# LN1 at the head of ScalarE's even slot, and ps_tv read out at that slot's end

### What is the reference?

```python
h = _layernorm(x) * (1 + ca) + sa                      # LN1
# attn: omega, zeta, F are projections of h (512 -> 64, 64, 128); per step
#   z_new = d_t * (S_t * z - DT * A_t * S_t * y);  y_new = d_t * (DT * S_t * z + S_t * y);  + F_t
# y = xs @ C.T + h @ D_mat.T
x = x + ga * _L0_attn_ref(h, ...)
h = _layernorm(x) * (1 + cb) + sb                      # LN2
xr = mu_r * h + (1 - mu_r) * h_prev                    # h_prev: the token before
xk = mu_k * h + (1 - mu_k) * h_prev
out = sigmoid(xr @ W_r) * (square(relu(xk @ W_k)) @ W_v)
x = x + gb * out
```

### What was edited?

ScalarE: sums1, squares1 (LN1's sums of x_in and of the squares) of chunk q + 3 go from behind softplus_parts of the even slot to its head, ahead of relu; normalise1 goes behind relu, ahead of shifted. GpSimd takes rstd1 ahead of rstd2. VectorE: output is split in read_out (reads ps_tv) and gated_out (the gate and the sum). An even unit is read out in its own slot's end, ahead of normalise2, rather than at the head of the next slot; residual there runs without recurrence steps beside it, and six steps taken in the odd slot are dropped, so that more of the recurrence is left for the next even slot.

```diff
--- before.py
+++ after.py
@@ -695,7 +695,12 @@
             for u in range(NUNIT):
                 q = u // 2
                 next_mix, next_cd, next_t1 = u + 1 < NUNIT, u + 2 < NUNIT, q + 3 < NCHUNK
+                if u % 2 == 0 and next_t1:
+                    sums1(q + 3)
+                    squares1(q + 3)
                 relu(u)
+                if u % 2 == 0 and next_t1:
+                    normalise1(q + 3)
                 if next_mix:
                     shifted(u + 1)
                 if u % 2 == 0:
@@ -711,15 +716,10 @@
                         mix_high(u + 1, 1)
                     if q + 2 < NCHUNK:
                         softplus_parts(q + 2)
-                    if next_t1:
-                        sums1(q + 3)
                     if q + 2 < NCHUNK:
                         squared_angle(q + 2)
                     if next_cd:
                         statistics2(u + 2)
-                    if next_t1:
-                        squares1(q + 3)
-                        normalise1(q + 3)
                 else:
                     if next_t1:
                         h_blocks(q + 3, (0, 1))
@@ -841,16 +841,19 @@
                                       ALU.add, ALU.mult).then_inc(s_xn2, 1)
                     yield

-            def output(u):
-
-                if u % UPB == 0:
-                    dve.wait_ge(s_gate_b, u // UPB * 16 + 16)
+            def read_out(u):
+
                 for i in range(TPU):
                     dve.wait_ge(s_v, u * TPU + i + 1)
                     dve.wait_ge(s_rt, u * TPU + TPU + i + 1)
                     dve.scalar_tensor_tensor(rt[:, i, :], rt[:, i, :], 1.0, ps_tv[:, i, :], ALU.add, ALU.mult)\
                        .then_inc(s_rv, 1)
                     yield
+
+            def gated_out(u):
+
+                if u % UPB == 0:
+                    dve.wait_ge(s_gate_b, u // UPB * 16 + 16)
                 for i in range(TPU):
                     dve.wait_ge(s_rv, u * TPU + TPU + i + 1)
                     dve.tensor_tensor(rt[:, i, :], rt[:, i, :], gate_b[:, :], ALU.mult).then_inc(s_rvg, 1)
@@ -1143,9 +1146,10 @@
                 next_mix, next_cd, next_t1 = u + 1 < NUNIT, u + 2 < NUNIT, q + 3 < NCHUNK
                 if s + 1 == UPB and next_mix:
                     new_columns(b + 1, tab_m, cur_m, s_cur_m)
-                if u:
-                    beside(rec, output(u - 1), 2)
                 if u % 2 == 0:
+                    if u:
+                        beside(rec, read_out(u - 1), 2)
+                        beside(rec, gated_out(u - 1), 2)
                     if next_mix:
                         beside(rec, mixes(u + 1), 1)
                     beside(rec, k_low(u), 2)
@@ -1160,13 +1164,15 @@
                         run(mix_low(u + 1, 1))
                     take(rec, 2)
                     if next_cd:
-                        beside(rec, residual(u + 2), 1)
-                        take(rec, 4)
+                        run(residual(u + 2))
+                        take(rec, 3)
+                    beside(rec, read_out(u), 2)
+                    if next_cd:
                         beside(rec, normalise2(u + 2), 1)
                 else:
                     if s // 2 + 3 == CPB and next_t1:
                         new_columns(b + 1, tab_h, cur_h, s_cur_h)
-                    take(rec, 6)
+                    beside(rec, gated_out(u - 1), 2)
                     if next_mix:
                         beside(rec, mixes(u + 1), 1)
                     if next_cd:
@@ -1180,7 +1186,8 @@
                         run(mix_low(u + 1, 1))
                     if next_cd:
                         beside(rec, normalise2(u + 2), 1)
-            run(output(NUNIT - 1))
+            run(read_out(NUNIT - 1))
+            run(gated_out(NUNIT - 1))


         @block.gpsimd
@@ -1222,10 +1229,10 @@

             for u in range(NUNIT):
                 q = u // 2
+                if u % 2 == 0 and q + 3 < NCHUNK:
+                    rstd1_of(q + 3)
                 if u + 2 < NUNIT:
                     rstd2_of(u + 2)
-                if u % 2 == 0 and q + 3 < NCHUNK:
-                    rstd1_of(q + 3)


 def kernel(**inputs):
```

### Where does the old version spend its time?

One profiled execution on the slowest core, in us unless ns is written; L12 is line 12 of the kernel. 1 busy time (PEld: TensorE's weight loads), 2 busy tenths in 40 slices (PEclk: granted clock), 3 DMA queues, 4 the chain that ended last, 5 costly groups with the idle time before them and its releaser, 6 DMA issues.

```text
span 1079.2 us, 14772 instructions
## 1 busy us (share of the span) xinstructions
PE 972.1 (90%) x4992; PEld 806.7 (75%) x4992; DVE 790.1 (73%) x2137; ACT 765.8 (71%) x1599; POOL 83.6 (8%) x123
## 2 busy tenths in 40 slices
PE   4856979899898989989898998989899898999997
PEld 1335768788687878868787886878788787887886
DVE  1477787695868868596886958688685967869663
ACT  6768867768777776877677687777768776764551
POOL 1350010100100010010100001010100101001000
PEclk9978989999899999999899998999999998999999
DMA  7551012020211202121120212112021211102001
GB/s 255 207 156 48 12 44 75 13 78 27 79 49 46 82 15 65 40 78 41 39 88 1 79 50 79 39 40 78 1 78 49 79 49 40 40 5 67 28 20 39
DMA packets 35259, 64.77 MB, mean 60 GB/s; under 512 B 3688, under 2 KB 4328, under 8 KB 35184
## 3 DMA queue, kind: packets, MB, share of 16 engines
q1 hardware_dynamic: 35184, 63.84, 17.6%
HBM read 47.02 MB, written 16.81 MB: 59 GB/s over the span
## 4 chain that ended last, share of the span: by engine, by line
PE 50%; ACT 28%; DVE 13%; issue 5%; DMA 2%; POOL 1%; SPq 1%; DVEq 0%; ACTq 0%
PE ps_kr L302 20%; PE ps_cd L302 12%; PE ps_tv L302 10%; ACT mix_full L596 5%; PE ps_pt L310 4%; ACT x_in L487 3%; ACT x_in L514 3%; DVE ee L892 2%; DVE mix_full L813 2%; ACT L561 2%; PE ps_pt L302 2%; PE ps_tv L344 2%; DVE x L832 1%; DVE rt L851 1%; ACT square_out L497 1%
## 5 line engine op out<-in xcount | busy, mean ns | idle before, releaser
L813 DVE SCALAR_TENSOR_TENSOR mix_full<-ps_tv,cur_m,mix_full 128x256 f32<-128x256 f32 x256 | 114.0, 477 | 15.4 <-ACT mix_full L596 15.3
L596 ACT ACTIVATE mix_full<-ps_tv,cur_m 128x255 f32<-128x255 f32 x256 | 119.6, 573 | 0.2 <-PE ps_tv L344 0.2
L615 ACT ACTIVATE kk<-ps_kr 128x512 f32<-128x512 f32 x64 | 36.4, 589 | 108.4 <-PE ps_kr L302 108.4
L1192 POOL TENSOR_SCALAR var<-sq 128x2 f32<-128x2 f32 (+1 forms) x48 | 16.4, 341 | 926.1 <-ACT square_out L497 926.1
L310 PE MATMUL ps_pt<-ident,x_in 128*128 128x128 f32 x256 | 46.8, 342 | 44.0 <-ACT x_in L514 36.1
L302 PE MATMUL ps_kr<-mix_k_hi,wk_hi 128*128 128x256 f32 x512 | 82.0, 282 | 0.2 <-issue 0.2
L302 PE MATMUL ps_kr<-mix_k_hi,wk_lo 128*128 128x256 f32 x512 | 81.4, 280 | 0.0
L302 PE MATMUL ps_kr<-mix_k_lo,wk_hi 128*128 128x256 f32 x512 | 81.4, 280 | 0.0
L302 PE MATMUL ps_cd<-wd_hi,h_hi 128*128 128x512 f32 x248 | 78.8, 445 | 0.0
L310 PEld LDWEIGHTS ps_pt<-ident,x_in 128*128 128x128 f32 x256 | 38.4, 177 | 50.8 <-ACT x_in L514 38.9
L302 PEld LDWEIGHTS ps_kr<-mix_k_hi,wk_hi 128*128 128x128 f32 x512 | 71.0, 189 | 4.7 <-issue 3.0
(11 more groups left out here) (172 smaller groups left out, 2395.8 us busy)
## 6 DMA issues: line engine op xcount, KB each, us to landing
x_in<-in_x SPq DMA_DIRECT2D x16, 1024.0 KB, 5.2
x<-in_x SPq DMA_DIRECT2D x32, 512.0 KB, 3.6
out<-x SPq DMA_DIRECT2D x32, 512.0 KB, 2.7
x<-in_wmod SPq DMA_DIRECT2D x4, 1024.0 KB, 6.5
mix_full<-in_wmod SPq DMA_DIRECT2D x2, 1024.0 KB, 7.4
x<-in_wd SPq DMA_DIRECT2D x1, 1024.0 KB, 4.9
x<-in_wr SPq DMA_DIRECT2D x1, 1024.0 KB, 7.4
x<-in_wv SPq DMA_DIRECT2D x1, 1024.0 KB, 5.5
```

The costliest lines, as they stand in the source:

```text
L596: mm = act.activation(mix[n][:, k, 1:UNIT], ps_tv[:, j, c * UNIT:(c + 1) * UNIT - 1], ACT.Identity, bias=cur_m[:, SHIFT + k:SHIFT + k + 1] ...
L615: act.activation(kk[:, i, :], ps_kr[:, i, :], ACT.Relu).then_inc(s_relu, 1)
L813: dve.scalar_tensor_tensor(mix[n][:, k, :], ps_tv[:, j, c * UNIT:(c + 1) * UNIT], cur_m[:, alpha + k:alpha + k + 1], mix[n][:, k, :], ALU. ...
L1192: pool.tensor_scalar(var[:, :], sq[:, :], 1.0 / D, EPS, ALU.mult, ALU.add).then_inc(s_var, 1)
```

### How long did it take before?

| what | value |
|---|---|
| time, median of 3 | 1082.84 us |
| the profiled execution | 1081.86 us |
| its span | 1079.2 us |
| TensorE busy (matmul) | 972.1 us, 90% |
| VectorE busy | 790.1 us, 73% |
| ScalarE busy | 765.8 us, 71% |
| GpSimd busy | 83.6 us, 8% |
| mean granted TensorE clock | 0.954 of full |

### Faster or slower?

New time over old: 0.964, so faster.

The changed kernel took 1043.85 us (median of 4 runs, 1041.33 to 1047.75) against 1082.91 us before: a ratio of 0.964, 95% interval 0.9606 to 0.9673. The profiled execution took 1043.46 us.

The account below looks back on a forecast made before the run. TensorE sets the loop's pace: 6.8 us a chunk of waits and slow clock gained, 4.2 us of new wait and clock lost, 2.6 us over 13 chunks, 34 us: 1048 us, 80% range 1016 to 1076 us.

Parts of the forecast that it names:

- both waits would go: At the odd slot's head, TensorE's waits for ps_tv's read (19.0 us) and LN1's output (36.1 us) go nearly wholly.
- the place of the new one: TensorE gets a new wait of about 3.2 us a chunk ahead of states_part, for the states' low half.
- LN1 at the slot's head delays the states: Even slot: shifted starts 4.5 us later, mixes add one; 5.5 us delay against 2.3 us slack.
- The slow clock: TensorE loses about 2.6 us a chunk behind the old waits, perhaps 1 us behind the new one.
- The rest still fits: tanh, LN2's statistics and the read-out still fit before k_product of the odd slot ends.
- The sum: 6.8 - 4.2 = 2.6 us a chunk gained, over 13 chunks 34 us: 1048 us.
- The forecast's other side: States 4.5 us later still; new wait and clock cost 8.5 us a chunk; near 1105 us; slower 0.13.

### Why was the prediction right, and where it missed?

**What made the kernel faster.** The loop alternates even and odd slots, two to a chunk of 512 tokens; in an odd slot TensorE also transposes LN1's output. It stood still at the head of every odd slot, 19.0 us in all for VectorE to read the last product out of ps_tv and 36.1 us for LN1's output, and ran at the lower clock behind it. With the change the first of these waits is gone and the second is 1.1 us, because LN1 now runs at the head of ScalarE's even slot and not at its end, and an even slot's ps_tv is read at that slot's end and not at the head of the next; in their place comes one of 32.7 us for the low half of the recurrence's states. 21.3 us less of these waits, 14.1 us less of busy time by the clock, and 3.3 us of smaller waits make the 38.7 us by which the profiled span fell. That both waits would go was forecast, and so was the place of the new one. The third part of the change, VectorE's residual (the first gated sum of a unit) run without recurrence steps between its operations, did not carry the gain: with the steps put back between them in the changed kernel it took 1044.69 us against 1043.85. LN1's move without VectorE's part took 1062.25 us, with the ps_tv wait still at 21.8 us.

**LN1 at the slot's head delays the states: right, over-sized.** The forecast had shifted (the step behind LN1 on ScalarE) start 4.5 us later, one microsecond more for VectorE's mixes, 5.5 us of delay against 2.3 us of slack, and 3.2 us of wait. Measured from k_product's start, shifted came 10.42 us behind it (481.43 - 471.01) where it was 6.39 us before (492.67 - 486.28): 4.0 us. ScalarE stood 0.41 us for the mixes, and not one microsecond. The states' low half ended 25.4 us behind k_product's start, where it was 20.9: 4.5 us. The slack was 2.4 us, as the low half ended at 507.14 us before and its product began at 509.57; the forecast's 2.3 is a small slip. So the wait was 2.08 us in that chunk, and (32.7 - 6.8) / 13 = 2.0 us on average without the first even slot, which alone waited 6.8 us and was not forecast.

**The slow clock: over-sized before, about right after.** The forecast took 2.6 us a chunk from one odd slot for all. In a kernel in which the waits hardly occur (the one before with only its residual run in one piece), matmuls were busy for 944.2 us; against 972.1 us before that is 27.9 us, an estimate of 2.1 us in each of 13 chunks. The changed kernel's 958.0 us leave 13.8 us, 1.1 us a chunk, where 1 us was forecast. The clock fell to 0.62 of full in a 4.5 us stretch behind one wait of 2.1 us and stayed up behind another of 1.8 us.

**The rest still fits: right.** LN2's normalise ended near 508.4 us for transposes that started at 510.84 us, without a wait. With the residual interleaved again in the changed kernel it ended at 510.96 us for transposes at 511.11 us, and the time was 0.9652 of before against 0.964.

**The sum.** The forecast was 2.6 us a chunk and 34 us; it came to 39 us. Three misses, in part against each other, brought the number so near, and that is luck. The waits fell by 21.3 us and not by 13 x (4.2 - 3.2) = 13 us, as the new wait was over-sized; the gain of clock was 14.1 us and not 13 x (2.6 - 1) = 21 us; and 3.3 us of smaller waits were not in the sum. (1082.84 - 34 is 1049 us, not 1048.) The forecast's other side, states 4.5 us later still and the new wait and its clock at 8.5 us a chunk (4.2 + 4.5 is 8.7), did not come: ScalarE waited for the recurrence's state in 3 places, 11.7 us in all, against 8.4 us in 2 before.

**What the forecast did not ask.** It read the late LN1 output as LN1's own length on ScalarE, and did not ask why ScalarE reached LN1's squares so late. In the kernel before, a chunk's residual and what waited for it (the L827 and L832 rows are the residual, L892 is a recurrence step):

```profile
511.31 0.68 DVE L827 TENSOR_TENSOR xn<-ps_cd,gate_a 128x512 f32<-128x512 f32 x1
...
513.97 0.68 DVE L827 TENSOR_TENSOR xn<-ps_cd,gate_a 128x512 f32<-128x512 f32 x1
514.57 1.74 DVE L892 RECIPROCAL ee<-ze 128x256 f32<-128x256 f32 x1
...
516.99 0.68 DVE L832 SCALAR_TENSOR_TENSOR x<-xn,x 128x512 f32<-128x512 f32 x1
...
517.72 0.20 ACT L506 ACTIVATE neg_mean<-sum 128x2 f32<-128x2 f32 x1 [4.12 <-DVE x L832]
```

ScalarE had been idle 4.1 us just before LN2's statistics and LN1's squares, waiting for that residual, 61.5 us in 15 waits, and the residual stopped between its four operations for recurrence steps, one of them a 1.74 us reciprocal. With nothing changed but those four operations run in one piece, and the same eight recurrence steps behind them, the kernel took 1000.8 us. LN1's move alone took 1062.25 us, VectorE's part alone (the residual in one piece, ps_tv read early, recurrence steps put off) 1042.06 us, and LN1's move added to the residual in one piece raised 1000.8 to 1033.17 us. The change's gain is real, but it comes by the dearer of two ways: it carries LN1 past the blockage, into ScalarE's fullest stretch, rather than removing the blockage.

### What carries over to other kernels?

When a late engine holds up the bottleneck, follow its queue back to the idle time in it, and ask what that waited for: here an off-path engine had put fill-in work between the operations of a result that others waited for. Fill-in work belongs behind such a result, in the same amount. Work moved to another slot is free only up to the slack of whatever comes last in that slot; 2.4 us of it were there, and 4.5 us were taken.

### What did the runs show of the hardware?

GpSimd's small operations took very different times beside different work of VectorE. LN1's rstd, on 128x4 elements, took 1.07 us on average before. In the two runs in which VectorE read ps_tv early and LN1 stayed late in the slot it took 2.15 and 2.18 us on average. These means hide an alternation: with VectorE's part alone and no recurrence steps put off, from the fourth chunk on rstd took 3.40 us in one chunk and 1.33 us in the next, and the operation behind it (norm_bias) 0.31 and then 1.26 us. TensorE's wait for LN1's output went with it, some 2.65 and then 1.55 us. Over the long ones VectorE ran products and sums of two SBUF operands (rt with gate_b, x with rt), with recurrence steps between them. The timeline of that run:

```profile
499.64 3.40 POOL L1202 TENSOR_TENSOR rstd<-var,minus_half 128x4 f32<-128x4 f32 x1
...
500.02 0.68 DVE L859 TENSOR_TENSOR rt<-rt,gate_b 128x512 f32<-128x512 f32 x1
...
501.16 0.68 DVE L859 TENSOR_TENSOR rt<-rt,gate_b 128x512 f32<-128x512 f32 x1
...
502.69 0.68 DVE L863 TENSOR_TENSOR x<-x,rt 128x512 f32<-128x512 f32 x1
```

With only the residual run in one piece, VectorE's 128x512 operations beside rstd were the reads of ps_tv, in PSUM, and rstd took 1.15 us on average.

The Trainium skill, "SBUF — State Buffer", section "Who interferes with whom", says that a VectorE instruction with two SBUF inputs contends with a GpSimd instruction that reads SBUF. The trace agrees in direction (2.18 against 1.15 us), but recurrence steps with two SBUF inputs (tree with tmp, 128x128) also ran beside an rstd of 1.01 us; no run here varied that operand alone, so the mechanism stays inferred.

A short wait of TensorE cost the clock in some places and not in others. In the changed kernel, of the 13 later waits for the states, six (1.81 to 2.50 us) were followed within 3 us by four matmuls that took 1.54 to 1.91 us instead of 1.09; behind the other seven (1.62 to 2.31 us) those four took 1.09 to 1.10 us. The length of the wait alone does not tell which.
